# Relative attention: the first batch's near terms stored in two halves, later ones in two pieces, and the fourth batch's tables moved

### What does this kernel compute?

```python
scores = jnp.einsum('bhqd,bhkd->bhqk', q, k) / scale
rel = build_relative_position(S, S, BUCKETS, MAX_REL)
...
c2p_att = jnp.einsum('bhqd,hpd->bhqp', q, pos_k)
c2p = jnp.take_along_axis(c2p_att, ..., axis=-1)
p2c_att = jnp.einsum('bhkd,hpd->bhkp', k, pos_k)
p2c = jnp.take_along_axis(p2c_att, ..., axis=-1)
p2c = jnp.swapaxes(p2c, -1, -2)
scores = scores + (c2p + p2c) / scale
probs = jax.nn.softmax(scores, axis=-1)
ctx = jnp.einsum('bhqk,bhkd->bhqd', probs, v)
```

### What was edited?

The store of batch 0's near terms is cut into two of 64 partitions (eight heads) each. The first window loads wait for the first half alone. The second is issued after the first group's window loads; the loads of group 2 (heads 8 to 11) and GpSimd's first build wait for it. The first pair of batch 1's table loads is issued right behind the first half, and the rest of that batch's are spread otherwise. Batches 1 to 3 store their near terms in two pieces in place of four. The fourth batch's twelve chunks are made at quads 15 to 26 (before: 13 to 24), and its table loads follow quads 24 to 33 (before: 21 to 30).

```diff
--- before.py
+++ after.py
@@ -116,7 +116,7 @@
 NEAR_AT = {0: 0, 3: 576, 1: 896, 2: 1344}
 BIAS_COLS = 1664
 FIRST_KEY = {t: NEAR_AT[t] - (2 * t - 1) * 64 for t in range(T4)}
-LATER_PIECES = tuple((q0, q0 + 16) for q0 in range(0, 64, 16))
+LATER_PIECES = ((0, 32), (32, 64))
 CHUNK_SPAN = CHUNK * S + MARGIN
 TAB_SPAN = MARGIN + TABLE_CHUNKS * CHUNK_SPAN
 
@@ -162,9 +162,9 @@
 
 
     steps = {}
-    for later, quads in ((1, [-1, -1, 0, 0, 1, 1, 2, 2, 3, 3]), (2, range(9, 19)), (3, range(21, 31))):
+    for later, first, quads in ((1, 2, [-4, -4, 0, 1, 1, 2, 2, 3]), (2, 0, range(9, 19)), (3, 0, range(24, 34))):
         for place, quad in enumerate(quads):
-            steps.setdefault(divmod(quad + T4, T4), []).append((later, place))
+            steps.setdefault(divmod(quad + T4, T4), []).append((later, first + place))
     return steps
 
 
@@ -1072,6 +1072,7 @@
         SLOTS_ = 6
         ROW_BUFS = 4
         EARLY = 2 * BATCH_CHUNKS
+        LAST = 3 * BATCH_CHUNKS
 
         stats, mv = sb("stats", [P, TILES, 6]), sb("mv", [P, TILES, 2])
         rstd, newton = sb("rstd", [P, TILES]), sb("newton", [P, 5, TILES])
@@ -1100,7 +1101,7 @@
         rows_out = [sem(f"rows_out{k}") for k in range(ROW_BUFS)]
         rows_in, far_out = [sem(f"rows_in{k}") for k in range(TABLE_CHUNKS)], sem("far_out")
         near_out = kept.enter_context(nc.semaphore(f"{name}_near_out"))
-        first_near_out = sem("first_near_out")
+        first_near_out = [sem(f"first_near_out{half}") for half in range(2)]
         near_steps, near_dve, near_pool = sem("near_steps"), sem("near_dve"), sem("near_pool")
         tiles_in = [sem(f"tiles_in{k}") for k in range(2)]
         bias_in = [sem(f"bias_in{t}") for t in range(T4)]
@@ -1124,7 +1125,9 @@
 
         def late_quad(cn):
 
-            return cn - EARLY + 1
+            return cn - EARLY + 1 if cn < LAST else cn - LAST + 15
+
+        late = {late_quad(cn): cn for cn in range(EARLY, B * BATCH_CHUNKS)}
 
         def view(what, offset, *dims):
             t = what[:, :].tensor
@@ -1196,11 +1199,12 @@
                     wait_chunk(b * BATCH_CHUNKS + place)
                     (load_q_rows, load_k_rows)[side](b, CHUNK_ORDER[pair], rows_in[pair])
 
-                def store_first_near():
+                def store_first_near(half):
 
                     part = 64 * WIN
-                    own = [(part, P), (1, part)]
-                    sp.dma_start(bass.AP(dram["near"].tensor, 0, own), bass.AP(near[:, :].tensor, 0, own)).then_inc(first_near_out, 16)
+                    own = [(part, P // 2), (1, part)]
+                    at = half * (P // 2) * part
+                    sp.dma_start(bass.AP(dram["near"].tensor, at, own), bass.AP(near[:, :].tensor, at, own)).then_inc(first_near_out[half], 16)
 
                 def store_far(b, part):
 
@@ -1244,11 +1248,14 @@
                         sp.wait_ge(far_out, 64)
                         load_tiles(0)
                 sp.wait_ge(near_dve, 1)
-                store_first_near()
+                store_first_near(0)
+                load_rows(1, 0)
+                load_rows(1, 1)
                 sp.wait_ge(filled, 1)
-                sp.wait_ge(first_near_out, 16)
+                sp.wait_ge(first_near_out[0], 16)
                 for t in range(T4):
                     load_bias(0, t)
+                store_first_near(1)
                 for cn in range(EARLY - ROW_BUFS, EARLY):
                     store_chunk(cn)
 
@@ -1266,12 +1273,13 @@
                         if n:
 
                             sp.wait_ge(neg_ready, 16 * (n - 1) + 4 * (t + 1))
-                            if g == 0 and t == 0:
+                            if n == GROUPS // 2 and t == 0:
+                                sp.wait_ge(first_near_out[1], 16)
+                            elif g == 0 and t == 0:
                                 sp.wait_ge(near_out, 16 * len(LATER_PIECES) * b)
                             load_bias(n, t)
-                        for cn in range(EARLY, B * BATCH_CHUNKS):
-                            if n and late_quad(cn) == 4 * (n - 1) + t:
-                                store_chunk(cn)
+                        if n and T4 * (n - 1) + t in late:
+                            store_chunk(late[T4 * (n - 1) + t])
                         for later, place in ROW_STEPS.get((n, t), ()):
                             if place == 0 and later > 1:
                                 sp.wait_ge(near_pool, later - 1)
@@ -1303,7 +1311,8 @@
 
                 for b in range(1, B):
                     if b == 1:
-                        pool.wait_ge(first_near_out, 16)
+                        for half in range(2):
+                            pool.wait_ge(first_near_out[half], 16)
                     near_build(pool, b, between).then_inc(near_pool, 1)
                     pool.wait_ge(near_pool, b)
                     for k, (q0, q1) in enumerate(LATER_PIECES):
@@ -1380,9 +1389,8 @@
                     if q < QUADS:
                         exp(4 * q + 2)
                         exp(4 * q + 3)
-                    cn = EARLY + q - 1
-                    if EARLY <= cn < B * BATCH_CHUNKS:
-                        copy_rows(cn, ps_g[:, :])
+                    if q in late:
+                        copy_rows(late[q], ps_g[:, :])
 
             @block.vector
             def _(dve):
@@ -1554,10 +1562,9 @@
                 for q in range(QUADS + 3):
                     if q < QUADS:
                         score(q)
-                    cn = EARLY + q - 2
                     if 3 <= q:
-                        if EARLY <= cn < B * BATCH_CHUNKS:
-                            pe.wait_ge(rows_ready, cn + 1)
+                        if q - 1 in late:
+                            pe.wait_ge(rows_ready, late[q - 1] + 1)
                         turn_heads(q - 3)
                     if 1 <= q <= QUADS:
                         turn(4 * (q - 1))
@@ -1567,14 +1574,13 @@
                     if 1 <= q <= QUADS:
                         turn(4 * (q - 1) + 2)
                         turn(4 * (q - 1) + 3)
-                    cn = EARLY + q - 1
-                    if EARLY <= cn < B * BATCH_CHUNKS:
-                        if cn == EARLY + 1:
-                            pe.wait_ge(rows_ready, cn)
+                    if q in late:
+                        if late[q] == EARLY + 1:
+                            pe.wait_ge(rows_ready, late[q])
                         if 3 <= q:
 
                             pe.wait_ge(heads_ready, q - 2)
-                        row_products(cn, ps_g[:, :])
+                        row_products(late[q], ps_g[:, :])
 
         clear_semaphores(nc, own_sems + aside.own_sems)
```

### What did one profiled run look like?

How to read it: one execution, slowest core, us unless ns; L and a number is a source line. 1 busy time by engine, 2 the same in 40 slices (tenths; PEclk the granted TensorE clock), 3 DMA queues, 4 the chain that set the end, 5 groups by cost and what they waited for, 6 DMA issues and landing times. The chain is left out here.

```text
span 788.1 us, 16609 instructions
## 1 busy us (share of the span) xinstructions
PE 583.0 (74%) x5220; PEld 415.8 (53%) x5220; DVE 531.4 (67%) x1878; ACT 436.4 (55%) x944; POOL 219.9 (28%) x274
## 2 busy tenths in 40 slices
PE   4488937645999999999999998343992660785860
PEld 3377923223666566666676676232992450354660
DVE  7611235815777777999999995871226888766787
ACT  2033514425888888888888884631551524464522
POOL 1752422000860391193040000056443100212000
PEclk9989977776999999999999999655996755799555
DMA  8569525899989899999954422625552000000001
GB/s 243 175 192 373 194 83 155 263 384 227 291 272 319 253 302 340 314 229 313 302 152 129 114 58 87 173 76 146 183 166 70 0 1 1 0 1 2 0 1 53
DMA packets 133601, 130.79 MB, mean 166 GB/s; under 512 B 29564, under 2 KB 109484, under 8 KB 131852
## 3 DMA queue, kind: packets, MB, share of 16 engines
q1 hardware_dynamic: 126668, 103.61, 46.1%
q0 software_dynamic: 4736, 25.07, 8.7%
q10 hardware_dynamic: 2112, 1.05, 0.5%
HBM read 73.43 MB, written 52.92 MB: 160 GB/s over the span
## 5 line engine op out<-in xcount | busy, mean ns | idle before, releaser
L1442 DVE CUSTOM_DVE_ANT_0 l0am_prob<-l0am_ps_s,l0am_bias 128x512 f32<-128x512 f32 x256 | 161.6, 687 | 54.0 <-PE l0am_ps_s L1519 34.2
L1361 ACT ACTIVATE l0am_prob<-l0am_prob,l0am_neg_top 128x512 f32<-128x512 f32 x256 | 172.2, 730 | 18.7 <-DVE l0am_neg_top L1442 18.7
L1531 PE MATMUL l0am_ps_t<-c_ident,l0am_prob 128*128 128x128 f32 x1024 | 137.7, 278 | 0.1
L1531 PEld LDWEIGHTS l0am_ps_t<-c_ident,l0am_prob 128*128 128x128 f32 x1024 | 113.4, 142 | 16.9 <-issue 16.1
L1355 ACT COPY l0am_probT<-l0am_ps_t 128x512 f32<-128x512 f32 x128 | 69.0, 590 | 43.9 <-PE l0am_ps_t L1531 43.9
L1519 PE MATMUL l0am_ps_s<-l0am_ks,l0am_qs 32*128 32x512 f32 x512 | 73.9, 647 | 19.9 <-DVE l0am_neg_top L1442 18.2
L1429 DVE COPY l0am_probT<-l0am_ps_t 128x512 f32<-128x512 f32 x128 | 82.1, 683 | 2.2 <-PE l0am_ps_t L1531 2.1
L593 ACT ACTIVATE l0f_h<-l0f_psU,l0f_experts 128x128 f32<-128x128 f32 x184 | 52.5, 369 | 47.5 <-PE l0f_psU L882 47.4
L764 DVE COPY l0f_xsT<-l0f_psT 128x128 f32<-128x128 f32 x46 | 13.4, 292 | 96.3 <-PE l0f_psT L872 96.3
L1544 PE MATMUL l0am_ps_c<-l0am_probT,l0am_v 128*9 128x128 f32 x2048 | 67.9, 273 | 0.9 <-issue 0.9
L509 POOL DMA_INDIRECT token_results<-l0f_ys,l0f_token_i x46 | 44.3, 963 | 61.4 <-DVE l0f_ys L774 60.8
(11 more groups left out here) (312 smaller groups left out, 975.9 us busy)
## 6 DMA issues: line engine op xcount, KB each, us to landing
l0am_bias<-near_terms SPq DMA_DIRECT2D x128, 192.0 KB, 4.7
near_terms<-l0am_near POOLq DMA_DIRECT2D x12, 1536.0 KB, 8.2
l0f_mine<-l0f_experts SPq DMA_DIRECT2D x46, 256.0 KB, 2.7
l0am_rows_k<-position_k SPq DMA_DIRECT2D x16, 448.0 KB, 6.2
near_terms<-l0am_near SPq DMA_DIRECT2D x1, 6144.0 KB, 19.8
position_q<-l0am_rows SPq DMA_DIRECT2D x20, 224.0 KB, 4.9
position_k<-l0am_rows SPq DMA_DIRECT2D x20, 224.0 KB, 5.2
l0am_rows_q<-position_q SPq DMA_DIRECT2D x20, 224.0 KB, 5.9
```

Source lines behind the costliest of these rows:

```text
L1361: nc.scalar.activation(prob[:, k, :], prob[:, k, :], ACT.Exp, bias=neg_top[:, k:k + 1], scale=-1.0)\
L1442: dve.tensor_tensor_reduce(out=prob[:, k, :], in0=ps_s[:, j, :], in1=bias[:, j, at:at + S], scale=-1.0, scalar=HUGE, op0=ALU.add, op1=ALU.min,
L1531: last = pe.transpose(ps_t[:, u % 2, i, :], prob[:, u % SLOTS_, i * P:(i + 1) * P], ident[:, :])
```

### How fast was the old version?

| | us |
|---|---|
| median of 3 runs (785.51 to 787.67) | 785.78 |
| profiled execution, its own time | 789.86 |
| profiled execution, span | 788.1 |
| busy: PE / DVE / ACT / POOL | 583.0 / 531.4 / 436.4 / 219.9 |
| main loop, first to last sum of scores and near terms (DVE L1442) | 183.4 to 475.8 |
| store of batch 0's near terms: one issue of 6144 KB, issue to landing | 19.8 |
| stores of batches 1 to 3: 12 issues of 1536 KB, median to landing | 8.2 |
| window loads (L1227): 128 issues of 192 KB, median to landing | 4.7 |

### What did the forecast say?

It took the attention's start as the bound, where VectorE waits for the first batch's near-term store: 8 us gained there, 4 lost at ScalarE's copy, 1.6 gained at the second batch's wait, 5.6 us in sum, giving 780.2 us (775.5 to 784.5).

### Faster or slower?

The kernel now needs 1.3% more time.

The changed kernel takes 796.99 us (median of 10 runs, 795.72 to 799.05), the kernel before 785.82 (10 runs, 784.02 to 793.05): 11.2 us more, ratio 1.0128, 95% interval 1.01 to 1.0156. The prediction was 780.2, in a range of 775.5 to 784.5. The profiled execution took 799.54, its span is 797.8.

A forecast was written before the change was run, and what follows sets the result against it.

The forecast's parts named there:

- What bounds the start: Start of the attention: VectorE idles 16.9 us, as its first window load waits for the whole 6 MB store to land.
- Half the bytes, half the time: First store: 3 MB lands in half of 19.8 us, plus about 1.5 for table loads behind it; 8 us gained.
- The second half in front of the chunk stores: ScalarE's first late table copy: its row buffer's chunk store travels behind the second half (10 us); some 4 us lost.
- The second batch's wait: VectorE's wait for batch 1's near terms: two pieces and a build some 8 us earlier remove 1.6 us.
- the move of the fourth batch's tables: Fourth batch: its tables move without a change in number and its near terms have slack; no effect.
- The rival: First store: half the partitions store at half rate, second half delays chunk stores some 10 us; about 793 us; slower 0.07.

### Why was the prediction wrong?

**What bounds the start.** I said that VectorE's first sum waits for the store of the first batch's near terms and the window load behind it. Right: in both kernels that wait ends there (16.9 us before, 18.5 after).

**Half the bytes, half the time: the step that failed.** I took 3 MB to land in half of the 19.8 us, plus 1.5 for the table loads behind, and counted 8 us as gained. The first half took 20.2 us. This is the main cause of the outcome, since it took away the gain and doubled the second half that others wait behind: a store out of partitions 0 to 63 alone ran at half the rate, 197 GB/s with the 16 DMA engines busy at a share of 0.96, where the store of 128 partitions ran at 410; each 48 KB packet took 3.83 us rather than 1.82, and those of the other half, 64 to 127, took as long. It is the set of partitions that does it: 64 partitions taken as 32 to 95 landed in 11.2 us with packets of 1.82 us. The table loads did not slow it: with nothing behind the first half until it had landed it took 19.4 us. The gain at the start was nothing (24.7 us from issue to first sum, 24.4 before). The Trainium skill, "SBUF — State Buffer", section "Door 1: The DMA port swizzle", says that a transfer's rate goes by how many of 16 ports its partitions reach, with bit 6 of the partition's number choosing between the two ports of a cluster. By that rule 0 to 63 reach 8 ports and 32 to 95 reach all 16; both measurements agree with it, at 3.83 and 1.82 us a packet.

**The second half in front of the chunk stores: right in mechanism, three times too small.** I foresaw that ScalarE's first late table copy would stand for a row buffer, since the chunk store that frees it travels behind the second half, and priced it at 4 us, with 10 us for that half and a start 8 us earlier (my own times, a copy due at 185 and a chunk landed at 190, give 5). The half took 18.1 us, the chunk store behind it 19.6 instead of 4.9, and ScalarE stood 11.8 us; the fourth step of the main loop (quad 3) came 13.3 us late, 1.5 us more than that wait. With the first store whole again and all else as changed, quad 3 has no stall and the kernel takes 783.97 us against 788.03 for the kernel before; with the cut alone added to the kernel before it takes 804.39, 10.3 us of it at quad 3 and 6.3 at quads 16 to 18, where the near terms of batch 1 then come late. So the cut costs more than all of the loss, and the rest of the change gives something back: 4.1 us in the medians, 2.5 of them in the loop. With the four chunk stores moved ahead of the second half the kernel still takes 794.53: the chunk stores then land in 4.7 to 5.2 us, but the second group's key tiles, behind the half on the queue, come late and TensorE stalls 8.4 us.

**The second batch's wait: right in size, only half right in its reason.** I expected 1.6 us at the step that waits for the near terms of batch 1, from two pieces in place of four and a build that starts some 8 us earlier. That step (quad 16) went from 6.7 to 5.1 us. But GpSimd's build started 9.8 us later (at 210.2 us, before at 200.4), since the table loads that it needs stood behind the second half. The two pieces took 25.3 us from first issue to last landing where four had taken 32.9, and the loop itself was 13 us late by then, so the near terms were still in time. That part is luck. With the first store whole the build starts at 190.7 us, nothing stalls, and quad 16 takes 5.1 us as well. I left out about 1 us more around quads 30 to 34 (22.1 us before, 21.1 after). I called the move of the fourth batch's tables neutral, and the table steps did even out.

**The sum.** In the terms of the prediction it was 8 - 4 + 1.6 = 5.6 us faster. Measured: nothing at the start, 13.3 lost, 2.6 gained, so 10.7 us slower in the loop, against 11.2 in the medians.

**The rival.** My one sentence for the slower side named this mechanism: half the partitions store at half the rate, and the second half then delays the chunk stores by 10 us, 793 us in all. It happened, at 797, with 13.3 us at quad 3 in place of the 10. I gave all of the slower side 0.07. The kernel before had no store of 64 partitions in its trace, so nothing there supported a half in half the time, and the chance should have been far higher.

### What carries over to other kernels?

Cutting this store by partitions at 64 did not halve its time: each half took about the time of the whole (20.2 and 18.1 us against 19.8), and what stood behind the second half on the queue waited for it. If the first part of a large store is wanted early, take it so that it has lower and upper partitions (32 to 95 landed in 11.2 us), or cut along the free dimension; the second of these was not tried here, though the two pieces of batches 1 to 3 are cut so and landed 3 MB in 12.8 us beside other traffic. Partitions 32 to 95 would not serve this kernel as they are, for its first group of heads needs 0 to 31: the run that stored them first waited for all three parts and took 793.46 us, against 787.64 for the kernel before, one run each. A transfer moved "out of the way" to the back of a queue is in front of everything issued later: look for the first engine that needs any of that, and expect that moving one victim ahead can expose the next, as it did here.

### What did the runs show of the hardware that I had not expected?

- The DMA engines' share does not show the loss: 0.96 at 197 GB/s and 0.96 at 410. Only the rate, or the time per packet (3.834 against 1.815 us), does.
- Issues behind the slow half took longer too. With the chunk stores moved ahead of it, SyncE's issue of the 256 KB load of group 1's query tiles took 10.85 us; the same issue took 1.71 us in the kernel before, and later ones of such loads there 0.43 to 1.84 us, from 210 to 300 us.
- Two stores from opposite halves of the partitions, one behind the other on one queue, did not fill each other's gap: their packets stayed at 3.83 us, and the second landed 32.6 us after its issue, against 19.6 for the same 6 MB in one store of 128 partitions.
- The loop came out of the stall of 11.8 us with a slower TensorE, and the other 1.5 us of the 13.3 lie there: from ScalarE's late copy to the next quad's first sum it took 6.8 us, against 5.3 with the first store whole, and the eight transposes, two table products and eight score products between took TensorE 1.94, 1.92 and 1.90 us, against 1.09, 1.02 and 1.14. That the clock is the whole reason was not tested apart. In the kernel after, TensorE's granted clock is 0.50 (1.2 GHz) from 199 to 207 us, after it stood from 195 to 203, and 0.54 in the next 4 us; before the stall it was 1.00 (2.4 GHz). The columns are start and end, length, the busy times of TensorE, its weight loads, VectorE, ScalarE and GpSimd, then the granted clock, the busy share of the DMA engines and GB/s:

```profile
191.00:195.00 4.00, 3.73 (x50) 1.95 (x48) 2.94 (x9) 1.44 (x3) 0.00 (x0) 1.00 0.96 197
195.00:199.00 4.00, 0.00 (x0) 0.00 (x0) 0.27 (x2) 0.00 (x0) 0.00 (x0) 0.76 1.04 197
199.00:203.00 4.00, 0.00 (x0) 0.00 (x0) 0.00 (x0) 0.00 (x0) 0.00 (x0) 0.50 0.48 117
203.00:207.00 4.00, 1.46 (x7) 1.49 (x8) 0.33 (x1) 2.76 (x5) 0.00 (x0) 0.50 0.99 229
207.00:211.00 4.00, 4.00 (x14) 1.16 (x12) 1.05 (x2) 2.19 (x5) 0.81 (x2) 0.54 1.01 274
```
